# Straight code instead of loops, and a new order of work in the opening of a four-layer kernel

## The chip, the cores and the metric

The kernel runs on one core of a Trainium2 chip. The metric is the device time of one execution in microseconds (us), lower is better. The engines are TensorE (PE: matmuls, and PEld: its weight loads), VectorE (DVE), ScalarE (ACT), GpSimd (POOL) and SyncE (SP, which issues the transfers here). Each engine works through its own program in order; semaphores tie them together.

## The reference

Four batches of 256 rows x 256 columns pass through four layers, each added to its input. The rows of a batch depend on nothing of another batch.

```python
x = x + L0_xattn(layernorm(x), gate_up, down)        # per batch: weights [256,256] and ctx [256,128]
x = x + L0_ffn(layernorm(x), w1, w2, w3)             # ternary weights, hidden 704
x = x + L1_xattn(layernorm(x), ctx, mask, Wq, Wk, Wv, Wo)   # 16 heads, 8 kv heads, 256 keys
x = x + L1_ffn(layernorm(x), router, sh_*, r_*)      # 1024 shared + 128 routed, all fp32

# L0_xattn: a quantized expert; each of its two linears is
s = sqrt(max(max|x|, eps) / max(max|w|, eps))        # one per column
xs, ws = x / s, w * s
x_q, w_q = round(xs / x_scale), round(ws / w_scale)  # x_scale, w_scale: row maxima / 127
out = x_q @ w_q.T * x_scale * w_scale.T
# and between them silu(gate) * up

# L0_ffn: w -> clip(round(w / mean|w|), -1, 1) for w1, w2, w3
y = (sigmoid(x @ w1.T) * (x @ w2.T)) @ w3.T
```

## The kernel before, in words

**Splits.** Products in fp32 are made from a high and a low part of each operand (`split_mm`: high x high, high x low, low x high). Everything that enters such a product is split: ScalarE writes the rounded high part, and VectorE or GpSimd subtracts it from the original for the low part. The ternary layer needs the split of its activations only.

**Prepared weights.** Wq and Wk are multiplied once into 16 matrices, Wo and Wv likewise. This is done in 16 units: `prep_unit(k)` on TensorE, `prep_hi(k)` on ScalarE, `prep_lo(k)` on VectorE. Two banks of PSUM take turns, and `prep_unit(k)` waits for `prep_lo(k - 2)`. The units are strewn over the opening, between the steps of batch 0.

**The opening (up to about 82.7 us).** Batch 0 goes through its quantized expert (`q_...`), its ternary layer (`bit_...`) and the norm ahead of attention (`lna`). For the expert, the chain is: statistics and `lnq_apply`, transposes `q_turn_x0`, column maxima, ratios (`q_ratio0`), powers on GpSimd (`q_roots`), diagonals (`q_spread_diagonals`), a matmul that spreads them over the partitions (`q_spread`, piece 0), scaling, row maxima and scales, rounding, transposes (`q_turn_rounded`, piece 1), bf16 copies (`q_bf`), the product (piece 2), dequantization, the gate (`q_tanh`, `q_sigmoid`, `q_gate_up`, `q_act`), and the same once more for the second linear (pieces 3 to 6, `s = 1`). Beside it run the prepared weights, the means of the ternary weights (`magnitudes`, a matmul, `ternary_scales`), their rounding (VectorE multiplies and clips w1 and w2, GpSimd multiplies w3) and the conversion to fp32r, the norms of the other batches' inputs (`xn_next`, transposed by `q_turn_next`, so that their column maxima are known early), and the splits of the feed-forward weights: six units `ffn_weights_hi` of 1152 columns on ScalarE, four `ffn_weights_lo` on GpSimd and two on VectorE.

**A batch.** `batch(b)` runs the 16 heads of batch b's attention. For head h TensorE transposes probabilities (`turn_probs(h)`), makes `queries(h + 4)`, `scores(h + 2)`, `project(h - 1)` and `mix(h)`; ScalarE does `mix_hi(h - 1)`, `probs_hi(h)`, `exps(h + 2)`; VectorE `mix_lo(h - 1)`, `row_inverses(h + 1)`, `probs_lo(h)`, `row_minima(h + 2)`; GpSimd `normalise(h + 1)`. Beside the heads the next batch's expert is computed in pieces placed by head, then its ternary layer and norm during this batch's feed-forward layer, and at its end the next batch's first two heads are begun. `q_take(b + 1)` copies the next batch's four scale columns to `sis` at head 0.

**Loops.** Every engine runs `batch(b, False)` for b = 0, 1, 2 in a hardware loop (`Fori`), with waits against values held in registers, and then `batch(3, True)` as straight code. I call the place where one batch's code ends and the next begins a seam.

## Time and profile before

| | |
|---|---|
| runs of the kernel | 458.97, 459.12, 461.33 us; median 459.12 |
| profiled execution | span 458.8 us from first to last instruction, 9176 instructions |
| busy time | TensorE 396.4 us, VectorE 308.7, ScalarE 226.8, GpSimd 183.3 |
| transfers | 16.71 MB, nearly all in the first 46 us, at 208 to 352 GB/s |
| chain that ended last | TensorE 53%, VectorE 19%, ScalarE 10%, "issue" 7%, GpSimd 6% |
| mean granted TensorE clock | 0.967 of full speed |

The span is what the stages below add up to. The profiled execution's own time is not given apart from the span; the runs' median stands 0.3 us above it. Busy time of TensorE counts overlapping matmuls once, and a busy engine need not be at its peak.

### The profile page before, as it was taken

Reading aid. Unit: us, or ns where it says so; the run is one execution under the profiler, and the core shown is the slowest. Engines: PE = TensorE matmul, PEld = TensorE weight load, DVE = VectorE, ACT = ScalarE, POOL = GpSimd, SP = SyncE. Lnnn points to the kernel's source line nnn. Section 1 sums busy time; section 2 is a strip of 40 time slices with the busy share of each in tenths; the row PEclk is TensorE's granted clock in tenths of the full one; section 3 lists DMA queues with packets and bytes.
Section 4 is the critical chain, followed back from the end, with each engine's and each line's share of the span. In section 5 each row is a group of like instructions: output and inputs, shape, how many; then the busy total and the mean of one; then the engine's idle time right before and its main releaser. Section 6 shows DMA issues by size and latency. Waiting matters only on the chain.

```text
span 458.8 us, 9176 instructions
## 1 busy us (share of the span) xinstructions
PE 396.4 (86%) x3034; PEld 370.7 (81%) x3034; DVE 308.7 (67%) x929; ACT 226.8 (49%) x622; POOL 183.3 (40%) x300
## 2 busy tenths in 40 slices
PE   0668746699989997999989997999899989998596
PEld 0547645599988997999979996999789989997495
DVE  3479777697786656778765757878765666765343
ACT  0276564356664343566644345565643356664132
POOL 2235284734463332354534333635633332332031
PEclk9977997899999999899999999999999999999799
DMA  7997001000000001100000002000000000000000
GB/s 208 352 342 287 1 1 47 2 2 1 1 1 1 1 1 47 28 0 0 1 0 0 0 1 73 1 0 1 0 0 0 1 23 1 2 2 0 1 1 23
DMA packets 15073, 16.71 MB, mean 36 GB/s; under 512 B 1536, under 2 KB 14016, under 8 KB 15040
## 3 DMA queue, kind: packets, MB, share of 16 engines
q1 hardware_dynamic: 15040, 16.33, 11.0%
q8 instruction: 13, 0.21, 0.2%
q14 instruction: 20, 0.16, 0.1%
HBM read 15.28 MB, written 1.05 MB: 36 GB/s over the span
## 4 chain that ended last, share of the span: by engine, by line
PE 53%; DVE 19%; ACT 10%; issue 7%; POOL 6%; DMA 2%; SPq 1%; DVEq 0%; POOLq 0%; ACTq 0%
PE bank_s L301 14%; PE bank_u L301 10%; PE bank_qa L301 7%; PE bank_o L301 5%; ACT prob L742 4%; PE bank_pt L301 4%; DVE prob L1327 4%; PE bank_pt L472 3%; DVE pt_lo L1338 2%; DMA wq_raw<-in_wqT 2%; POOL act_lo L1008 2%; POOL prob L1001 2%; PE bank_x L333 2%; PE bank_s L569 2%; PE bank_u L418 2%
## 5 line engine op out<-in xcount | busy, mean ns | idle before, releaser
L1001 POOL TENSOR_SCALAR prob<-prob,row_inv,valid_b 128x256 f32<-128x256 f32 x128 | 71.5, 568 | 83.5 <-DVE row_inv L1334 83.3
L742 ACT ACTIVATE prob<-prob,row_min 128x256 f32<-128x256 f32 x128 | 64.1, 502 | 73.5 <-DVE row_min L1327 73.5
L1338 DVE TENSOR_TENSOR pt_lo<-bank_pt,pt_hi 128x512 fp32r<-128x512 f32 x64 | 44.2, 690 | 16.0 <-ACT pt_hi L708 15.7
L1344 DVE TENSOR_TENSOR ut_lo<-bank_u,ut_hi 128x256 fp32r<-128x256 f32 x64 | 27.0, 422 | 38.0 <-ACT ut_hi L708 37.6
L1327 DVE CUSTOM_DVE_ANT_0 prob<-bank_s,masked 128x256 f32<-128x256 f32 x128 | 48.7, 418 | 3.7 <-PE bank_s L301 3.3
L301 PE MATMUL bank_u<-pt_hi,cx_hi 128*128 128x256 f32 x128 | 38.0, 297 | 10.3 <-DVE pt_lo L1338 10.1
L708 ACT ACTIVATE pt_hi<-bank_pt 128x512 fp32r<-128x512 f32 x64 | 37.6, 587 | 12.7 <-PE bank_pt L472 12.7
L1013 POOL TENSOR_TENSOR act_lo<-act_raw,act_hi 128x256 fp32r<-128x256 f32 x32 | 23.9, 747 | 47.9 <-ACT act_hi L801 47.9
L301 PE MATMUL bank_o<-c_hi,ut_hi 128*128 128x256 f32 x128 | 39.2, 306 | 4.5 <-DVE ut_lo L1344 4.5
L472 PE MATMUL bank_pt<-ident,prob 128*128 128x128 f32 x256 | 39.3, 277 | 3.6 <-POOL prob L1001 3.3
L301 PE MATMUL bank_qa<-xt_hi,a_hi 128*128 128x256 f32 x128 | 40.8, 319 | 0.7 <-DVE qa_lo L1316 0.7
L301 PE MATMUL bank_s<-cxT_hi,qa_hi 128*128 128x256 f32 x128 | 36.8, 287 | 1.7 <-DVE qa_lo L1316 1.7
L472 PEld LDWEIGHTS bank_pt<-ident,prob 128*128 128x128 f32 x256 | 30.0, 142 | 9.0 <-POOL prob L1001 7.5
L801 ACT CAST act_hi<-act_raw 128x256 fp32r<-128x256 f32 x36 | 14.6, 406 | 45.1 <-DVE act_raw L1371 45.1
L301 PE MATMUL bank_qa<-xt_lo,a_hi 128*128 128x256 f32 x128 | 36.1, 282 | 0.0
L301 PE MATMUL bank_u<-pt_hi,cx_lo 128*128 128x256 f32 x128 | 36.1, 282 | 0.0
L301 PE MATMUL bank_u<-pt_lo,cx_hi 128*128 128x256 f32 x128 | 36.0, 281 | 0.0
L301 PE MATMUL bank_s<-cxT_lo,qa_hi 128*128 128x256 f32 x128 | 36.0, 281 | 0.0
L301 PE MATMUL bank_qa<-xt_hi,a_lo 128*128 128x256 f32 x128 | 35.9, 281 | 0.0
L301 PE MATMUL bank_s<-cxT_hi,qa_lo 128*128 128x256 f32 x128 | 35.9, 280 | 0.0
L301 PE MATMUL bank_o<-c_hi,ut_lo 128*128 128x256 f32 x128 | 35.7, 279 | 0.0
L301 PE MATMUL bank_o<-c_lo,ut_hi 128*128 128x256 f32 x128 | 35.7, 279 | 0.0
(234 smaller groups left out, 1304.6 us busy)
## 6 DMA issues: line engine op xcount, KB each, us to landing
wq_raw<-in_wqT SPq DMA_DIRECT2D x4, 512.0 KB, 8.8
wo_raw<-in_wo SPq DMA_DIRECT2D x4, 512.0 KB, 9.5
w_raw<-in_w12T SPq DMA_DIRECT2D x1, 1408.0 KB, 8.8
gate_raw<-in_gateT SPq DMA_DIRECT2D x2, 576.0 KB, 7.7
up_raw<-in_upT SPq DMA_DIRECT2D x2, 576.0 KB, 9.5
down_raw<-in_downT SPq DMA_DIRECT2D x2, 576.0 KB, 11.3
x<-in_x SPq DMA_DIRECT2D x4, 256.0 KB, 4.7
guT<-in_guT SPq DMA_DIRECT2D x4, 256.0 KB, 6.9
```

Of the source, the lines that this page charges most:

```text
L301: last = pe.matmul(out_ap, w, r, start=start and n == 0, stop=stop and n == len(passes) - 1, skip_group_check=True)
L333: pe.matmul(dst[:, 0:w], ones[:, :], dg[:, 0:w // P, :].rearrange("p a c -> p (a c)"), start=True, stop=True).then_inc(S["q_spread"], 1)
L418: last = pe.matmul(bank["u"][:, t * D:(t + 1) * D], half[0:rows, c % 3, t * P:(t + 1) * P], w3[0:rows, c, :], start=(c == 0 and t == 0 and ...
L472: last = pe.transpose(bank["pt"][:, s * T + t * P:s * T + (t + 1) * P], prob[:, h % 2, t, s * P:(s + 1) * P], ident[:, :])
L708: act.activation(dst, src, ACT.Copy, scale=scale).then_inc(done, 1)
L742: last = act.activation(row, row, ACT.Exp, scale=-1.0, bias=row_min[:, h % 2, t:t + 1], accum_out=row_sum[:, h % 2, t:t + 1])
L801: act.copy(act_hi[:, c % 3, :], act_raw[:, c % 3, :]).then_inc(S["ffn_hi"], 1)
L1001: last = pool.tensor_scalar(row, row, row_inv[:, h % 2, t:t + 1], valid_b[:, 0:1], ALU.mult, ALU.mult)
L1013: pool.tensor_tensor(act_lo[:, c % 3, :], act_raw[:, c % 3, :], f32(act_hi[:, c % 3, :]), ALU.subtract).then_inc(S["ffn_lo"], 1)
L1327: last = dve.tensor_tensor_reduce(out=prob[:, h % 2, t, :], in0=src[:, t * T:(t + 1) * T], in1=masked[:, :], scale=1.0, scalar=3.0e38, op0 ...
L1338: dve.tensor_tensor(pt_lo[:, :, :].rearrange("p s t -> p (s t)"), bank["pt"][:, :], f32(pt_hi[:, :, :].rearrange("p s t -> p (s t)")), ALU ...
L1344: dve.tensor_tensor(ut_lo[:, :], bank["u"][:, 0:T], f32(ut_hi[:, :]), ALU.subtract).then_inc(S["u_l"], 1)
```

## The change

1. All `Fori` loops become Python loops: the three looped batches are emitted as straight code on every engine, with waits against constants. `LINKS` and the base of VectorE's self-links go.
2. Loads: the inputs x of batches 1 to 3, w1/w2 and w3 come ahead of the attention weights, whose first three quarters follow; the turned expert weights of batches 1 to 3 come after those.
3. The splits of the feed-forward weights leave the opening. They become twelve units of 576 columns: the high part on ScalarE at heads 1 to 12 of batch 0, the low part, all of it now on GpSimd, at heads 2 to 13.
4. The opening is ordered anew on each engine. TensorE runs pieces 0 and 1 and the ternary means ahead of the first prepared unit. ScalarE begins with an exponential on two numbers, then `xn_next`, the magnitudes, and only then `q_bf(0, 0)`. VectorE makes batch 0's diagonals instead of GpSimd, takes the statistics of batches 1 to 3 behind them, and moves every `prep_lo` later.
5. Rounding of the ternary weights (multiply and add) goes from VectorE and GpSimd to ScalarE, in place, with a bias tile `magic`.
6. Small edits: `q_roots` is one instruction instead of two, `q_take` is gone and the diagonals read `root0`, the ratios take fewer steps, and the inverse of the weights' maxima is made ahead.

The core of the diff (the parts that only rename or drop `isinstance` are left out):

```diff
-FFN_UNITS = 6
-FFN_LO_POOL, FFN_LO_DVE = (0, 1, 3, 5), (2, 4)
+FFN_LOADS = 6
+FFN_UNITS = 2 * FFN_LOADS
...
 # SyncE
-            attention_weights(0)
             for b in range(1, NB):
                 sp.dma_start(x[:, b, :, :], x_rows(x_in, b)).then_inc(S["x_in"], 16)
             sp.dma_start(w12_raw[:, :, :], w12T_in.rearrange("(k p) n -> p k n", p=P)).then_inc(S["w12_in"], 16)
-            attention_weights(1)
...
+            attention_weights(0)
+            attention_weights(1)
+            attention_weights(2)
             for b in range(1, NB):
                 turned_expert_weights(b, "guT_in")
-            attention_weights(2)
             attention_weights(3)
...
 # TensorE, the opening
             q_turn_x0()
+            q_piece(0, 0)
+            q_piece(1, 0)
+            pe.wait_ge(S["abs_done"], 4)
+            pe.matmul(bank["u"][:, 0:4], ones[:, :], gsum[:, :], start=True, stop=True).then_inc(S["gamma_mm"], 1)
+            q_piece(2, 0)
             prep_unit(0)
-            q_piece(0, 0)
             prep_unit(1)
+            q_piece(3, 0)
             prep_unit(2)
-            q_piece(1, 0)
             prep_unit(3)
-            q_piece(2, 0)
+            q_piece(4, 0)
             prep_unit(4)
             prep_unit(5)
-            q_piece(3, 0)
-            pe.wait_ge(S["abs_done"], 4)
-            pe.matmul(bank["u"][:, 0:4], ones[:, :], gsum[:, :], start=True, stop=True).then_inc(S["gamma_mm"], 1)
-            q_piece(4, 0)
+            q_piece(5, 0)
             prep_unit(6)
+            q_piece(6, 0)
             prep_unit(7)
-            q_piece(5, 0)
+            q_turn_next()
             prep_unit(8)
-            q_piece(6, 0)
-            q_turn_next()
+            bit_turn(0)
             prep_unit(9)
             prep_unit(10)
-            bit_turn(0)
-            prep_unit(11)
             pe.wait_ge(S["w12_ready"], 2)
...
-            with pe.Fori(0, NB - 1) as b:
+            for b in range(NB - 1):
                 batch(b, False)
...
 # ScalarE, the opening
+            act.activation(warm[:, :], ones[:, 0:2], ACT.Exp)
+            act.wait_ge(S["lnq_shift"], 1)
+            ... six xn_next (moved up)
             act.wait_ge(S["w12_in"], 16)
             magnitudes(w12[:, :, 0:BIT], w12_raw[:, :, 0:BIT], 0)
...
+            q_bf(0, 0)
+            q_wscale(0, 0)
+            prep_hi(0)
+            q_tanh(0)
+            prep_hi(1)
+            act.wait_ge(S["gamma_inv"], 1)
+            ternary_round12(0)
+            ternary_round12(1)
+            prep_hi(2)
+            ternary_round3()
+            prep_hi(3)
             prep_hi(4)
             prep_hi(5)
...
 # ScalarE and GpSimd, attention of batch 0
+                    if b == 0 and 1 <= h <= FFN_UNITS:
+                        ffn_weights_hi(h - 1)
...
+                    if b == 0 and 2 <= h < FFN_UNITS + 2:
+                        ffn_weights_lo(h - 2)
...
 # VectorE, the opening
             q_ratio0(0, 1)
-            q_take(0)
             q_ctx_amax(0)
-            prep_lo(0)
+            q_spread_diagonals0(0)
+            dve.wait_ge(S["x_in"], 16 * (NB - 1))
+            link(lnq_stats_of([1, 2, 3]))
+            lnq_variances(range(1, NB))
             q_scaled_w(0, 0)
...
             q_round_w0(0)
-            prep_lo(1)
-            prep_lo(2)
-            q_bf_w(0)
...
             dve.wait_ge(S["lnq_pow"], 2)
             ... lnq_shift
+            q_bf_w(0)
             ternary_scales()
-            prep_lo(4)
-            prep_lo(5)
+            q_dequant(0, 0).then_inc(S["q_hs"], 1)
+            prep_lo(0)
+            q_sigmoid(0)
+            prep_lo(1)
+            q_ratio1(0)
+            prep_lo(2)
+            q_spread_diagonals0(1)
+            prep_lo(3)
             q_scaled_w(0, 1)
...
             q_round_w0(1)
-            prep_lo(6)
-            ternary(0)
-            prep_lo(7)
-            ternary(1)
+            prep_lo(4)
+            ternary12_clip()
             q_dequant(0, 1).then_inc(S["q_out"], 1)
             q_residual0()
+            ln_stats_of(0, "lnb")
+            prep_lo(5)
+            ln_apply(0, "lnb")
+            prep_lo(6)
+            ternary3_clip()
+            prep_lo(7)
+            ln_lo(0, "lnb", xt_hi, xt_lo)
             prep_lo(8)
```

## Rows read from the trace of the kernel before

**Rows 1.** The page, busy time, share and instructions of each engine:
```profile
PE 396.4 (86%) x3034; PEld 370.7 (81%) x3034; DVE 308.7 (67%) x929; ACT 226.8 (49%) x622; POOL 183.3 (40%) x300
```

**Rows 2.** Busy time of each engine by stage; then clock, DMA share, GB/s:
```profile
62.20:82.70 20.50, 10.88 (x69) 9.54 (x69) 17.36 (x36) 10.56 (x20) 14.05 (x9) 0.83 0.10 28
82.70:180.70 98.00, 92.65 (x735) 87.71 (x735) 69.73 (x215) 49.35 (x145) 42.97 (x72) 0.98 0.01 2
180.70:277.30 96.60, 91.78 (x732) 87.01 (x731) 67.86 (x217) 49.58 (x145) 40.73 (x71) 0.98 0.03 9
277.30:373.10 95.80, 90.88 (x733) 86.20 (x731) 67.95 (x218) 49.56 (x145) 40.70 (x71) 1.00 0.03 9
```

**Rows 3.** Timeline at the seams between batches: start, length, engine, what [idle before]:
```profile
82.40 2.59 DVE L1196 COPY sis<-root 128x4 f32 x1
...
182.28 0.17 DVE L1196 COPY sis<-root 128x4 f32 x1 [1.56 <-issue]
...
279.79 0.39 PE L301 MATMUL bank_u<-pt_hi,cx_hi 128*128 128x256 f32 x1 [2.17 <-DVE pt_lo L1338]
...
373.76 0.39 PE L301 MATMUL bank_u<-pt_hi,cx_hi 128*128 128x256 f32 x1 [0.40 <-DVE pt_lo L1338]
```

**Rows 4.** Timeline of the opening, batch 0's chain:
```profile
9.65 1.37 POOL L936 TENSOR_TENSOR root<-ratio,half_exp 128x2 f32<-128x2 f32 x2 [3.68 <-DVE ratio L1189]
...
11.41 1.42 POOL L958 TENSOR_SCALAR dg<-ident,sis 128x128 f32<-128x128 f32 x4 [0.39 <-DVE sis L1196]
...
15.00 1.91 PE L333 MATMUL bank_x<-dg,ones 128*128 128x512 f32 x2
...
17.82 0.74 DVE L1221 TENSOR_TENSOR qw<-gu,bank_x 128x256 f32<-128x256 f32 x2
...
23.92 0.60 ACT L721 ACTIVATE qT<-bank_x 128x512 bf16<-128x512 f32 x1 [3.50 <-PE bank_x L344]
...
34.85 0.48 DVE L1221 TENSOR_TENSOR qw<-cx,bank_x 128x128 f32<-128x128 f32 x2 [0.52 <-PE bank_x L333]
...
47.56 0.66 PE L309 MATMUL bank_x<-ident,xn 128*128 128x128 f32 x4 [1.56 <-DVE xn L1141]
...
49.72 0.36 PE L301 MATMUL bank_s<-xt_hi,w 128*128 128x256 f32 x1 [0.64 <-DVE xt_lo L1147]
...
62.24 0.69 DVE L1293 TENSOR_TENSOR x<-bank_u,x 128x512 f32<-128x512 f32 x1 [2.12 <-PE bank_u L418]
```

**Rows 5.** Statistics (timeline) and two lines of ScalarE: min/median/max ns, first, last:
```profile
29.00 0.74 DVE L1156 BATCH_NORM_STATS2 lnq_stats<-x 128x6 f32<-128x256 f32 x2
...
L873 ACT ACTIVATE xn_next<-x,lnq_shift,lnq_rstd x6: 596/597/598, 32.6 to 35.1; 128x256 f32<-128x256 f32 x6
...
L851 ACT ACTIVATE w<-w_raw x4: 405/1311/1380, 27.0 to 31.3; 128x1408 fp32r<-128x1408 f32 x2, 128x1280 fp32r<-128x1280 f32 x1, 64x256 fp32r<-64x256 f32 x1
```

**Rows 6.** The page, DMA issues: count, KB each, us to landing:
```profile
x<-in_x SPq DMA_DIRECT2D x4, 256.0 KB, 4.7
```

**Rows 7.** Layer norm and weight splits by line: min/median/max ns, first, last:
```profile
L1141 DVE TENSOR_SCALAR xn<-x,ln_mv,ln_rstd x24: 400/411/2698, 46.8 to 429.9; 128x256 f32 x18, 128x256 f32<-128x256 f32 x6
...
L1090 POOL TENSOR_TENSOR gate_lo<-gate_raw,gate_hi x2: 2616/2634/2652, 61.7 to 65.1; 128x1152 fp32r<-128x1152 f32 x2
...
L846 ACT CAST gate_hi<-gate_raw x2: 1147/1153/1159, 60.5 to 61.5; 128x1152 fp32r<-128x1152 f32 x2
```

**Rows 8.** Timeline in the attention of a looped batch:
```profile
288.28 0.51 ACT L742 ACTIVATE prob<-prob,row_min 128x256 f32<-128x256 f32 x1 [1.44 <-DVE row_min L1327]
...
291.57 0.51 ACT L742 ACTIVATE prob<-prob,row_min 128x256 f32<-128x256 f32 x1 [0.96 <-DVE row_min L1327]
...
319.57 1.42 POOL L976 TENSOR_SCALAR qw<-qw,qrecip 128x128 f32<-128x128 f32 x4 [2.59 <-DVE qrecip L1240]
320.98 1.09 POOL L1001 TENSOR_SCALAR prob<-prob,row_inv,valid_b 128x256 f32<-128x256 f32 x2
...
322.12 0.66 PE L472 MATMUL bank_pt<-ident,prob 128*128 128x128 f32 x4 [0.26 <-POOL prob L1001]
```

More of the change, by code:

```diff
@@ L55 @@
 SCALE = float(DH) ** -0.5
-LINKS = 29
 ATT_UNITS = 2 * PAIRS
@@ L213, in f32, with ffn_part @@
             return ap.bitcast(F32)
-        def ffn_unit(u, tensors):
-            which, half = u // 2, u % 2
-            t = tensors[which]
-            if which < 2:
-                return t[:, half, :]
-            n = FFN_CHUNKS * D // 2
-            return t[:, :, :].rearrange("p c d -> p (c d)")[:, half * n:(half + 1) * n]
+        def ffn_part(u, tensors, parts):
+            which, part = u // parts, u % parts
+            t = tensors[which]
+            n = ND * FFN // parts
+            flat = t[:, :, :].rearrange("p k n -> p (k n)" if which < 2 else "p c d -> p (c d)")
+            return flat[:, part * n:(part + 1) * n]
+        def ffn_unit(u, tensors):
+            return ffn_part(u, tensors, FFN_UNITS // 3)
         block = ctx.enter_context(nc.Block())
@@ L231, in expert_weights @@
             def expert_weights(b):
-                if not (isinstance(b, int) and b == 0):
+                if b > 0:
                     sp.wait_ge(S["q_rounded"], 2 * b)
@@ L901, in _ @@
                 if c == 0:
+                    prep_hi(11)
+                if c == 1:
                     prep_hi(12)
-            for u in range(3):
-                ffn_weights_hi(u)
             prep_hi(13)
@@ L917, in _ @@
             queries_hi(0, 1)
-            with act.Fori(0, NB - 1) as b:
+            for b in range(NB - 1):
                 batch(b, False)
@@ L977, in q_round @@
                                               ALU.mult, ALU.add)
-                if part == 1 or (isinstance(b, int) and b == 0):
+                if part == 1 or b == 0:
                     last.then_inc(S["q_rounded"], 1)
@@ L1101, in _ @@
             normalise(0, 0)
-            ffn_weights_lo(FFN_LO_POOL[-1])
-            with pool.Fori(0, NB - 1) as b:
+            for b in range(NB - 1):
                 batch(b, False)
@@ L1190, in q_ratio0, with q_spread_diagonals0 @@
                 last.then_inc(S["q_ratio0"], 1)
-            def q_take(b):
-                if isinstance(b, int):
+            def q_spread_diagonals0(s):
+                if s == 0:
                     dve.wait_ge(S["q_roots"], 1)
-                dve.tensor_copy(sis[:, :, :], root0[:, :, b, :]).then_inc(S["q_sis"], 1)
+                    columns = [root0[:, i, 0, k:k + 1] for i in range(2) for k in range(ND)]
+                else:
+                    dve.wait_ge(S["q_root"], 1)
+                    columns = [sis[:, i:i + 1] for i in range(2)]
+                hold()
+                for j, column in enumerate(columns):
+                    last = dve.tensor_scalar(dg[:, j, :], ident[:, :], column, 1.0, ALU.mult, ALU.mult)
+                last.then_inc(S["q_diag"], 1)
             def q_ratio1(b):
@@ L1443, in before @@
                 def before(h):
-                    if last:
-                        return
-                    if h == 0:
-                        q_take(nxt)
-                    elif h == 7:
+                    if not last and h == 7:
                         q_sigmoid(nxt)
@@ L1633, in _ @@
             queries_lo(0, 1)
-            ffn_weights_lo(FFN_LO_DVE[1])
-            dve.wait_ge(S["q_roots"], 2)
-            start = links["n"]
-            with dve.Fori(0, NB - 1) as b:
-                links["base"], links["n"] = b * LINKS + start, 0
+            for b in range(NB - 1):
                 batch(b, False)
-                assert links["n"] == LINKS, links["n"]
-            links["base"], links["n"] = start + (NB - 1) * LINKS, 0
             batch(NB - 1, True)
```

198 lines of the change are left out of this document (85 added, 113 removed).

## The prediction

> **What bounds the kernel now.** I read the page first. TensorE is busy 86% of the span, VectorE 67%, ScalarE 49%, GpSimd 40% [rows 1]. That is an average over stages with different limits, so the second view was the table of stages [rows 2]: an opening up to 82.7 us, three batches of 98.0, 96.6 and 95.8 us that run in a loop, and a last batch outside it. TensorE is 94 to 95% busy in the three looped batches and only 53% in the stretch from 62.2 to 82.7. The change works on the opening, on the first batch and on the seams between batches, so those were read instruction by instruction.
>
> The seams: when a looped batch begins, VectorE does nothing for 1.56 us although its inputs are there (the row says "issue"), and the first mixing matmul of TensorE comes after a gap of 2.17 us. At the seam into the last batch, which is already straight code, the same gap is 0.40 us [rows 3]. The loop therefore costs 1.8 us at a seam.
>
> The first seam has another cause too. A copy of four numbers, `q_take` at line 1196, takes 2.59 us there against 0.17 in a later batch [rows 3]; GpSimd is in the middle of its last weight split, line 1090. The same happens at the layer norm ahead of batch 0's attention: each of the two instructions of line 1141 takes 2.7 us, against a median of 0.41, as long as each of GpSimd's splits (2.6) that run beside them [rows 7]. TensorE waits for both.
>
> **The change, part by part.** All times below are positions in the profiled execution, whose span is 458.8 us; the median of the runs is 0.3 above it, and the forecast keeps that distance.
>
> *Batch 0's opening, first half: no gain at the point that counts.* Up to the spread of the scales the new order is faster. The two powers become one (1.37 us to about 0.7), and the four diagonals go from GpSimd (1.42 us) to VectorE, whose small instructions of this kind take about 0.2 each: the diagonals are ready near 10.9 instead of 12.8. The spread (1.91 us) no longer stands behind a weight product, so it ends near 12.9 instead of 16.9 [rows 4]. VectorE now takes the statistics of the other batches first, 6 x 0.37 + 0.7 = 2.9 us [rows 5] from 10.9, if those rows of x have landed (issued at 3.8 to 5 us and 4.7 to landing [rows 6], so by about 10), and starts scaling at 13.9 instead of 17.8: 3.9 ahead. But the shift of the other batches' norm is emitted only after rounding, at about 18.1, and ScalarE's queue now holds six `xn_next` (3.05 us in all) and four sums of magnitudes (4.4 us) ahead of `q_bf(0, 0)` [rows 5]. Behind them `q_bf` starts at 18.2 + 3.1 + 4.4 = 25.7; before it started at 23.92 [rows 4]. The chain is 1.8 late instead of 4 ahead. The weights of the ternary layer are issued right behind those rows of x and are not what it waits for.
>
> *Second half: later.* `q_tanh` now stands behind `prep_hi(0)`, which waits for a weight product that TensorE starts only after `q_product`: +1. `prep_lo(2)` stands ahead of the diagonals and `prep_lo(3)` ahead of the second scaling, and both wait for ScalarE behind the three rounding passes that moved to it (2 x 1.4 + 1.7 us, sized by the magnitudes [rows 5]): the second scaling starts near 39.1 instead of 34.85 [rows 4], 4.2 late. The clip of VectorE is now the only pass there (the multiply pass of 1.9 us is gone), which gives back 2: the layer norm's transpose could go at 49.5 instead of 47.56. TensorE, though, holds `prep_unit(7)`, twelve transposes and `prep_unit(8)` ahead of it, 3.4 us from 48.7, and `prep_unit(10)`, ahead of the ternary layer, waits for `prep_lo(8)`, which VectorE issues after `ln_lo`. The ternary layer begins near 55.9 instead of 49.72 and ends its residual at 67.8 instead of 62.24 [rows 4]: **+5.5**. The bounds: 0, if these waits overlap where I have added them, and +8, with cold TensorE all along.
>
> *The splits leave the opening.* The norm ahead of attention loses 2 x (2.70 - 0.41) = **-4.6** [rows 7]. `ctx_split_lo`, the inverse and the ratios now stand ahead of `ln_lo` (+0.4) and the split of `up_lo` no longer delays the first minima (-0.2): **+0.2**. The first transposes of probabilities come near 82.4 instead of 81.3.
>
> *The first seam.* Without the blocked copy, the loop entry and GpSimd's late diagonals, the second head starts as at the straight seam, 2 us after the first mixing matmul. Before, TensorE ran at half clock from about 87 to 91 (0.98 over that batch [rows 2]). Together **-4.4** (bounds -3 and -5).
>
> *The splits beside batch 0's attention.* Twelve pieces of 576 columns each: on ScalarE 0.6 us (half of 1.15), on GpSimd 1.4 (half of 2.65, plus the fixed part) [rows 7]. GpSimd is 42% busy in that batch, so there is room for 17 us, but not at every place. Two steps: (a) A head's cycle runs over exp on ScalarE, the high part of the mix behind it, VectorE's low parts and minima, and back to exp: 288.28 to 291.57, 3.29 us, and that equals TensorE's work for a head [rows 8]. A piece of 0.6 behind the exps lengthens it to 3.9. Heads in which TensorE also has a quantization piece are longer already and absorb it; about six do not: 6 x 0.5 = 3. (b) In five places `ffn_weights_lo` stands between a late step of the next batch and the next head's normalisation: after the rounding at heads 3 and 10, after `q_gate_up` at 6, after `q_residual` at 12 and after `power` at 13. Head 10 shows how tight this is: rounding from 319.57, normalisation at 320.98, the transposes at 322.12 straight behind it after an idle of 0.26 [rows 8]. Each costs up to 1.4, and about 1.0 beyond what (a) already costs: +5. Sum **+8**, bounds +3 (GpSimd hidden, only (a)) and +10.
>
> Here a rule bears on the size. The rows show VectorE's instruction waiting for one whole instruction of GpSimd, twice in a row, 2.7 us each [rows 7]. The Trainium skill, "SBUF — State Buffer", section "Who interferes with whom", says that the two engines share a port pair under an exclusive lock, and that whoever comes second waits for the full instruction; by this rule the trace agrees, and pieces of half the size bound each wait to 1.4. With that rule the sigmoid at head 7 and the norm at head 14 carry about 1.2 each of the sum above; if the engines only shared the rate, those would vanish and the result would be 2.4 lower.
>
> *Straight code.* Two seams inside the loop at 2.17 - 0.40 = 1.77 each, and the diagonals of the next batch are done before the seam instead of on its path: **-3.8** for both. The batch from 180.7 shows a clock of 0.98 and is 0.8 longer than the next, which has 1.00 [rows 2]; with no gap of 2 us at its head I take **-0.8** (bounds 0 and -1). Waits against constants instead of registers: heads in the last, straight batch also take 3.3 us, so nothing.
>
> The smaller edits (one power for two, fewer links in the ratios, the early table load, `q_take` gone in the looped batches) lie beside TensorE's work, and are worth nothing; with that cover gone they would give 0.3 us a batch.
>
> Sum: +5.5 - 4.6 + 0.2 - 4.4 + 8 - 3.8 - 0.8 = +0.1. Span 458.9, time about **459.2**; I say 459.
>
> **The rivals.** *The pieces are hidden* (faster). For it: GpSimd and ScalarE are idle more than half of that batch, and a late head may be caught up in the heads that TensorE bounds. Against it: the idle of 0.26 and the cycle of 3.29. With +3 for +8 the time is 454; if the opening also loses only 2, it is 451. It holds from the point where the pieces cost under 5.5. *The waits of the new opening pile up* (slower): the ternary layer starts after 58 and the pieces cost 10. For it: `prep_lo` steps in VectorE's queue ahead of the chain make the chain wait for ScalarE's whole queue. The price is +2.5 + 2 = 463.5; it decides once the ternary layer begins after 58.3. *TensorE's clock falls in batch 0's attention*: its gaps there grow. A dip like those of the looped batches, 0.98 over 98 us, costs 2 us [rows 2], to 461. Against it: the last batch has gaps in each head. *Straight code brings nothing at the seams*, because the 1.56 us are not the loop's: +4, to 463; the seam at 373 speaks against it.
>
> **How the numbers follow.** Within 0.5% of before (2.3 us, about what a measurement of this kernel can tell from no change) lies the forecast, with 0.37. The pieces hidden, or the opening less late than added up: 0.36, all of it faster. The waits piling up 0.17, the clock alone beyond the bound 0.05, no gain at the seams 0.05: 0.27 slower. Range for 8 in 10: 451.5 to 465; the likeliest case alone is 456.8 to 461.4.
>
> **What would show it.** The start of the first ternary matmul (55.9; right if 53 to 58) and `q_bf(0, 0)` near 25.7 behind ScalarE's sums; line 1141 at 0.4 us each ahead of attention; a seam gap near 0.4; heads 2 to 4 of batch 0 at 3.9 us instead of 3.3; normalisations of heads 5, 8, 12, 14, 15 directly behind a split on GpSimd. The prediction is wrong if the first seam comes before 78 us, or if batch 0 from its first transposes to the next seam is not longer than the batches behind it by 6 to 9 us.

## The result, and the profile after

The changed kernel takes 464.52 us (median of 4 runs, 463.67 to 465.59); the kernel before, beside it, 459.05 (458.67 to 461.33). The ratio is 1.0118, with a 95% interval of 1.0077 to 1.0159: 1.2% slower, 5.5 us above the forecast of 459.0, inside its range.

The profiled execution of the changed kernel took 463.87 us and has a span of 462.1. The page's line of busy times (against [rows 1]):

```profile
PE 395.1 (85%) x3034; PEld 368.7 (80%) x3034; DVE 299.1 (65%) x927; ACT 233.1 (50%) x633; POOL 182.1 (39%) x299
```

VectorE lost 9.6 us of work and ScalarE gained 6.3, yet the span grew: busy time says nothing here. The stages, each batch cut at its first transposes of probabilities (columns as in [rows 2], where the cuts lie 1 to 2 us behind these):

```profile
62.20:83.00 20.80, 13.58 (x97) 11.92 (x95) 13.50 (x41) 8.18 (x21) 7.02 (x9) 1.00 0.11 28
83.00:183.80 100.80, 93.08 (x731) 87.06 (x732) 67.00 (x207) 56.66 (x157) 58.47 (x86) 1.00 0.00 1
183.80:278.10 94.30, 90.93 (x732) 86.39 (x731) 67.57 (x215) 49.75 (x145) 40.81 (x72) 1.00 0.03 10
278.10:372.50 94.40, 90.93 (x733) 86.36 (x731) 67.58 (x215) 49.65 (x145) 39.89 (x69) 1.00 0.04 10
372.50:462.10 89.60, 75.64 (x592) 72.11 (x590) 48.16 (x154) 39.68 (x118) 23.09 (x39) 0.94 0.02 7
```

From first transposes to first transposes batch 0 is 3.6 us longer than before, and the next two are 2.3 and 1.3 shorter. GpSimd has 15.5 us more to do in batch 0 (58.47 against 42.97). The opening, from the timeline (against [rows 4]):

```profile
10.22 0.88 DVE L1210 TENSOR_SCALAR dg<-ident,root 128x128 f32<-128x128 f32 x4 [0.48 <-POOL root L954]
...
13.80 0.75 DVE L1237 TENSOR_TENSOR qw<-gu,bank_x 128x256 f32<-128x256 f32 x2
...
17.87 3.06 ACT L880 ACTIVATE xn_next<-x,lnq_shift,lnq_rstd 128x256 f32<-128x256 f32 x6 [15.58 <-DVE lnq_shift L1570]
...
25.20 0.58 ACT L723 ACTIVATE qT<-bank_x 128x512 bf16<-128x512 f32 x1
...
37.03 0.48 DVE L1237 TENSOR_TENSOR qw<-cx,bank_x 128x128 f32<-128x128 f32 x2
...
46.98 2.04 PE L649 MATMUL bank_o<-wo_raw,wvT 128*128 128x256 f32 x4 [4.19 <-DVE c_lo L1525]
...
47.08 0.73 DVE L1146 TENSOR_SCALAR xn<-x,ln_mv,ln_rstd 128x256 f32<-128x256 f32 x2 [0.24 <-POOL ln_rstd L949]
...
52.91 0.60 PE L312 MATMUL bank_x<-ident,xn 128*128 128x128 f32 x4
...
56.55 0.36 PE L304 MATMUL bank_s<-xt_hi,w 128*128 128x256 f32 x1
...
68.95 0.69 DVE L1309 TENSOR_TENSOR x<-bank_u,x 128x512 f32<-128x512 f32 x1 [2.13 <-PE bank_u L421]
...
71.87 0.74 DVE L1146 TENSOR_SCALAR xn<-x,ln_mv,ln_rstd 128x256 f32<-128x256 f32 x2 [0.22 <-POOL ln_rstd L949]
...
83.03 0.66 PE L475 MATMUL bank_pt<-ident,prob 128*128 128x128 f32 x4 [1.46 <-POOL prob L1020]
```

The reader should see three things. Batch 0's chain is 4.0 us ahead when the scaling begins (13.80 against 17.82) and 1.3 behind at the bfloat16 copy (25.20 against 23.92). The norm of the ternary layer is done at 47.8, 0.3 later than before, but is turned only at 52.91: TensorE first waited 4.19 us for VectorE's subtraction of unit 5, then ran unit 7, twelve transposes and unit 8, at half of its clock (1.2 GHz) from 45.9 to 52.7. And the norm ahead of attention (71.87) takes 0.74 us for its two instructions, where each had taken 2.7 [rows 7].

**Where the time went.** The easiest ruler is the transposes of probabilities, one group for each of the 64 heads. The table gives the start of head 0's in batch 0; then the distance from head 0 to head 1 in batches 0 / 1 / 2 (the seam); from head 1 to head 15 in batch 0 (in batches 1 and 2 it is 50.3 to 50.5 in every kernel); from head 15 to the next batch's head 0, mean of three (the feed-forward stretch); and from the last head 15 to the end. The kernels below the first two are the experiments, told further down.

| kernel | head 0 | seams | heads 1 to 15, batch 0 | feed-forward stretch | end | span |
|---|---|---|---|---|---|---|
| before | 81.32 | 7.31 / 7.82 / 6.85 | 51.30 | 38.51 | 37.11 | 458.8 |
| after | 83.03 | 3.92 / 5.02 / 5.03 | 57.82 | 38.98 | 38.80 | 462.1 |
| e1, straight code alone | 80.88 | 7.17 / 5.27 / 5.27 | 50.83 | 38.52 | 37.08 | 454.0 |
| e2, the same, tiles 64 bytes on | 80.82 | 6.45 / 5.26 / 5.26 | 50.30 | 38.97 | 38.12 | 454.8 |
| e13, the same, tiles 128 bytes on | 78.24 | 6.44 / 5.27 / 5.27 | 50.43 | 38.61 | 38.37 | 451.8 |
| e3, after, tiles as before | 85.41 | 3.92 / 5.03 / 5.02 | 57.83 | 38.59 | 38.26 | 462.9 |
| e4, old opening, pieces in attention | 75.86 | 3.93 / 5.27 / 5.27 | 57.43 | 38.47 | 37.07 | 451.9 |
| e5, after, GpSimd's pieces first | 83.59 | 3.93 / 5.02 / 5.03 | 55.39 | 38.97 | 38.80 | 460.3 |
| e6, and ScalarE's pieces first | 83.28 | 3.93 / 5.02 / 5.03 | 51.27 | 38.99 | 38.81 | 455.9 |
| e7, e4 with both | 74.36 | 3.92 / 5.27 / 5.27 | 51.69 | 38.51 | 37.80 | 445.5 |
| e9, after, product earlier | 81.55 | 3.93 / 5.02 / 5.02 | 57.77 | 38.99 | 37.56 | 459.4 |
| e10, after, turn earlier | 79.95 | 3.91 / 5.02 / 5.02 | 57.77 | 38.96 | 38.62 | 458.6 |
| e11, after, opening mended | 78.76 | 3.93 / 5.03 / 5.02 | 57.77 | 38.97 | 38.90 | 457.9 |
| e12, e11 with e6's places, tiles as before | 78.10 | 3.92 / 5.03 / 5.04 | 51.26 | 38.50 | 38.33 | 449.0 |

Two rows can be subtracted term by term: what the table leaves out, the heads of batches 1 and 2 and those of the last batch (50.8 to 51.1 us), is the same to 0.3. Differences under 1 us in the first and the last column are not evidence by themselves. Stretches at half clock lie at other places, and add up to other lengths, in each execution. The ternary layer's residual stands at 62.24, 61.02, 61.75 and 61.52 us in before, e1, e2 and e13, whose openings have the same order, so a term of the opening is good to 1 or 2 us.

### The profile page after: what moved, and what is told of

It is laid out like the page before. It is cut to its first block, busy times and chain, and to the rows that moved or that the text cites. A ratio compares the mean times of both kernels' runs of the same rounds, so it can differ in the third digit from the quotient of the medians.

```text
span 462.1 us, 8508 instructions
## 1 busy us (share of the span) xinstructions
PE 395.1 (85%) x3034; PEld 368.7 (80%) x3034; DVE 299.1 (65%) x927; ACT 233.1 (50%) x633; POOL 182.1 (39%) x299
## 4 chain that ended last, share of the span: by engine, by line
PE 46%; DVE 23%; ACT 17%; POOL 7%; issue 6%; DMA 1%; DVEq 0%; POOLq 0%
PE bank_s L304 12%; PE bank_u L304 9%; ACT prob L744 7%; DVE prob L1343 6%; PE bank_qa L304 5%; PE bank_pt L304 4%; PE bank_o L304 3%; PE bank_pt L475 3%; POOL prob L1020 3%; DVE pt_lo L1354 2%; DVE ut_lo L1360 2%; ACT ut_hi L710 2%; PE bank_s L571 2%; PE bank_u L421 2%; DVE rowmax L1251 1%
## 5 line engine op out<-in xcount | busy, mean ns | idle before, releaser
L1354 DVE TENSOR_TENSOR pt_lo<-bank_pt,pt_hi 128x512 fp32r<-128x512 f32 x64 | 44.2, 691 | 15.6 <-ACT pt_hi L710 15.1
L475 PE MATMUL bank_pt<-ident,prob 128*128 128x128 f32 x256 | 39.1, 275 | 6.9 <-POOL prob L1020 6.6
```

The source lines that it names most:

```text
L475: last = pe.transpose(bank["pt"][:, s * T + t * P:s * T + (t + 1) * P], prob[:, h % 2, t, s * P:(s + 1) * P], ident[:, :])
L1354: dve.tensor_tensor(pt_lo[:, :, :].rearrange("p s t -> p (s t)"), bank["pt"][:, :], f32(pt_hi[:, :, :].rearrange("p s t -> p (s t)")), ALU ...
```

## The experiments

Times and ratios stand beside the kernel before, run in turn on the same chip; e1 to e4 share a chip, e5, e6, e9 and e10 another, and e7, e11, e12 and e13 a third, where the kernel before took 458.74, 459.05 and 459.61 us.

**e1: straight code alone.**

```diff
-            with pe.Fori(0, NB - 1) as b:        # and on the other engines
+            for b in range(NB - 1):
```

> The kernel before with its five hardware loops written out, and nothing else. Theory A (the loop's entry on VectorE costs a seam, everything else in the loops is free): the gap of TensorE at the seams at 180 and 277 falls from 2.2 to 0.4 us and the second head starts 1.8 to 2.8 us earlier at each, so 3.6 to 5 us faster than before, near 455. The blocked copy at the first seam stays. Rival B (straight code makes every matmul of the feed-forward layer slower, 0.120 us instead of 0.118 apart, through its instruction fetch): the same gain at the seams, but 0.45 us given back in each feed-forward stretch and over 1 in the tail, so 457.

455.82 us (450.27 to 457.26), ratio 0.9899 (0.9845 to 0.9952). Theory A holds; the feed-forward stretches stay at 38.52 us, so that rival B falls. The two seams behind batch 0 fall from 7.82 and 6.85 to 5.27 us, and the idle time ahead of the first mixing matmul is what the straight seam had [rows 3]:

```profile
180.39 0.38 PE L301 MATMUL bank_u<-pt_hi,cx_hi 128*128 128x256 f32 x1 [0.47 <-DVE pt_lo L1338]
...
274.61 0.38 PE L301 MATMUL bank_u<-pt_hi,cx_hi 128*128 128x256 f32 x1 [0.47 <-DVE pt_lo L1338]
```

**e2: the same with 64 bytes between two tiles.** The changed kernel has three small tiles where the one before had one; every tile behind them lies 64 bytes later. Nothing reads or writes the two tiles added here.

```diff
+        shift0, shift1 = sb("shift0", [P, 1]), sb("shift1", [P, 1])
         rowmax = sb("rowmax", [P, 4])
```

> As e1_straight, with two unused tiles of four bytes that move every later tile up by 64 bytes, as the new small tiles of the change do. Theory A (the place of the tiles sets the pace of the matmuls in the feed-forward layer): matmuls on yt_hi and act_hi take 282 ns instead of 278 and the stretch from the last head of a batch to the next batch's first is 38.98 us instead of 38.5: 1.5 to 2.5 us slower than e1_straight. Rival B (the pace comes from the straight code or from elsewhere): the same time as e1_straight within 0.5 us, and the same pace.

456.9 us, ratio 0.9955 (0.9923 to 0.9988). Each feed-forward stretch is 38.97 instead of 38.52 us, as theory A has it; the medians differ by 1.1 us, less than expected and too little to count. **e3** takes the shift out of the changed kernel:

```diff
-        sis = sb("sis", [P, 2])
-        magic = sb("magic", [P, 1])
-        warm = sb("warm", [P, 2])
+        small = sb("small", [P, 5])
+        sis, magic, warm = small[:, 0:2], small[:, 2:3], small[:, 3:5]
```

> The changed kernel with its three small tiles in one, so that every later tile lies where it lay before. Theory A (place of the tiles): the feed-forward stretches return to 38.5 us and the tail loses about 1 us, so 462 to 463 against 464.5. Rival B (not the place): 464.5, and stretches of 38.98.

463.67 us, ratio 1.0097 (1.0062 to 1.0132). The stretch is 38.59, nearly what it was before the change. Its opening happened to be 2.4 us longer, with 3.4 us more at half clock, so that the total shows little of it. **e13** shifts by 128 bytes instead:

```diff
+        shift0, shift1, shift2, shift3 = (sb(f"shift{i}", [P, 1]) for i in range(4))
         rowmax = sb("rowmax", [P, 4])
```

> The kernel before with straight code and four unused tiles of 32 bytes ahead of the row maxima, so that every tile behind them lies 128 bytes later. The same with two such tiles, 64 bytes, had 38.97 us from a batch's last head to the next batch's first where none had 38.52. Theory (what counts is where a row of a tile begins within 128 bytes): 38.5 again. Rival (any shift of these tiles against the ones ahead of them costs, or the bank of the tiles by a coarser measure): 38.9 or more.

455.55 us, ratio 0.9924 (0.9897 to 0.9951), stretch 38.61: most of the loss is gone, as the theory has it, but 0.1 us stays that it doesn't explain. One group of 64 matmuls shows the pace, in the kernel before, after, and in e2, e13 and e3 in this order (busy us, mean ns of one):

```profile
L301 PE MATMUL bank_u<-down_hi,act_lo 128*128 128x256 f32 x64 | 17.8, 278 | 0.0
```
```profile
L304 PE MATMUL bank_u<-down_hi,act_lo 128*128 128x256 f32 x64 | 18.1, 282 | 0.0
```
```profile
L302 PE MATMUL bank_u<-down_hi,act_lo 128*128 128x256 f32 x64 | 18.1, 282 | 0.0
```
```profile
L302 PE MATMUL bank_u<-down_hi,act_lo 128*128 128x256 f32 x64 | 17.9, 280 | 0.0
```
```profile
L303 PE MATMUL bank_u<-down_hi,act_lo 128*128 128x256 f32 x64 | 17.8, 278 | 0.0
```

So the place of tiles alone costs 0.46 us a batch here: 1.4 over the three stretches, and 0.5 once more in the last batch. The runs' times cannot resolve 2 us; the stretches can, since those of one kernel agree to 0.1.

**e4: the old opening, straight code, pieces in batch 0's attention as in the changed kernel.** The loads, the opening and the tiles are those of before, except that the splits of the feed-forward weights are gone from the opening:

```diff
-            ffn_weights_lo(FFN_LO_POOL[0])       # and the other five, and six ffn_weights_hi
...
+                    if b == 0 and 1 <= h <= FFN_UNITS:      # ScalarE, behind the exps
+                        ffn_weights_hi(h - 1)
...
+                    if b == 0 and 2 <= h < FFN_UNITS + 2:   # GpSimd, last in the head
+                        ffn_weights_lo(h - 2)
```

> Straight code and the twelve pieces beside batch 0's attention exactly as in the change, with the opening's old order of work and loads. Theory A (the pieces cost 7 to 8 us in batch 0's attention wherever they come from; the norm ahead of it gains 4.6 and the first seam 2.4 to 4.4; the new opening loses 5.5): heads 1 to 15 of batch 0 take 57.8 us instead of 51.3, the norm's two instructions 0.4 us each, and the time is about 459 + 7.5 - 4.6 - 3 - 4 = 455. Rival B (the pieces only cost because the new opening leaves batch 0 with other things late): heads 1 to 15 take 52 to 53 us and the time is near 449.

452.75 us (451.86 to 455.08), ratio 0.9868 (0.983 to 0.9906), 2.3 below theory A's time; heads 1 to 15 take 57.43, as it says, and rival B falls. Against e1: head 0 comes 5.0 us earlier, the first seam is 3.2 shorter, heads 1 to 15 take 6.6 more. The changed kernel differs from e4 in the shift and in the new opening, loads, moved rounding and small edits included: head 0 at 83.03 instead of 75.86. In medians of runs taken in turn on one chip, e3, which has no shift either, lies 10.9 us above e4. **The new opening is the costly part of the change;** which of its edits costs what is not told apart here.

**e5 and e6: the pieces at other places.** e5 moves GpSimd's piece ahead of the late step in five heads:

```diff
                     if h + 1 < H:
                         normalise(b, h + 1)
+                    if b == 0 and h in (3, 6, 10, 12, 13):
+                        ffn_weights_lo(h - 2)
```

> The changed kernel with one thing moved: in batch 0's attention, at heads 3, 6, 10, 12 and 13, GpSimd does its piece of the feed-forward weights directly behind the normalisation, ahead of the next batch's quantisation step of the same head, where it stood behind it. Theory (the pieces cost because one of GpSimd's, 1.4 us, is in its queue ahead of a normalisation that TensorE soon waits for): the heads that run 5.2 to 5.9 us in the changed kernel (4 to 5, 5 to 6, 11 to 12) come down by 1 to 2 us each, batch 0's 15 head periods together from 57.8 to 53 or 54 us, and the whole is some 4 us (0.9%) below the changed kernel's 464.5. Rival (the pieces cost because ScalarE's part, ahead of the next head's exponentials, is late): GpSimd's order changes nothing, the 15 periods stay at 57 to 58 and the time within 0.3% of the changed kernel's.

461.66 us, ratio 1.0057 (1.0036 to 1.0079). The rival falls. The distance from head 1 to head 15 (for which the expectations have "15 periods") falls from 57.82 to 55.39, less than the theory's 53 to 54: heads 4 to 5 and 11 to 12 come down from 5.42 and 5.87 to 3.88 and 4.48, but 5 to 6 goes up from 5.18 to 5.89. How a piece costs, in the changed kernel at head 5:

```profile
100.73 1.42 POOL L1037 TENSOR_TENSOR gate_lo<-gate_raw,gate_hi 128x576 fp32r<-128x576 f32 x1
102.14 1.09 POOL L1020 TENSOR_SCALAR prob<-prob,row_inv,valid_b 128x256 f32<-128x256 f32 x2
...
103.29 0.66 PE L475 MATMUL bank_pt<-ident,prob 128*128 128x128 f32 x4 [1.40 <-POOL prob L1020]
```

TensorE's idle 1.40 us is about the piece's 1.42; with the piece moved, in e5, this head is 1.54 shorter. e6 moves ScalarE's pieces too:

```diff
+                    if b == 0 and 1 <= h <= FFN_UNITS:
+                        ffn_weights_hi(h - 1)
                     if h + 2 < H:
                         exps(b, h + 2, ...)
-                    if b == 0 and 1 <= h <= FFN_UNITS:
-                        ffn_weights_hi(h - 1)
```

> As the run before it, and besides ScalarE does its piece (0.8 us) ahead of the exponentials of two heads on, in the time in which it waits for their row minima, where it stood behind them. Theory (both engines' pieces delay the chain from scores to turned probabilities, each by its place alone): the 15 head periods of batch 0 come to 50.5 to 52 us, as in batches 1 to 3, and the time to about 458 us, some 6 to 7 below the changed kernel. Rival (the engines have no idle time of a length that takes a piece, so that it costs wherever it stands): the periods stay above 55 us and the time above 462.

457.05 us (456.61 to 458.63), ratio 0.997 (0.9949 to 0.9991). Heads 1 to 15 take 51.27 us: the theory holds, and the rival falls. ScalarE's piece, 0.66 us in both kernels, now lies in the idle time ahead of the exponentials, and 0.88 us of that time is left (ScalarE in e6):

```profile
98.58 0.66 ACT L851 CAST gate_hi<-gate_raw 128x576 fp32r<-128x576 f32 x1
100.12 0.51 ACT L745 ACTIVATE prob<-prob,row_min 128x256 f32<-128x256 f32 x1 [0.88 <-DVE row_min L1346]
```

**e9: the product let through in the new opening.**

```diff
+            q_bf(0, 0)                           # ScalarE, behind xn_next
             act.wait_ge(S["w12_in"], 16)
             magnitudes(..., 0)
+            q_wscale(0, 0)
             magnitudes(..., 1)
+            q_tanh(0)
...
             q_piece(2, 0)                        # TensorE, moved ahead of the means
             prep_unit(0)
             prep_unit(1)
             pe.wait_ge(S["abs_done"], 4)
```

> The changed kernel with the opening's first product let through: ScalarE turns the rounded operands to bfloat16 (0.58 us) directly behind the six normalised tiles of batches 1 to 3 and ahead of the four sums of ternary weights' magnitudes (4.4 us), TensorE's matmul for those sums goes behind the product and two weight-product units, and VectorE's four small scale operations behind the second ratio. Theory (batch 0's chain in the new opening stands 4.3 us on ScalarE behind work that is not its own, and that delay passes on to the ternary layer): the bfloat16 copy at 21 instead of 25.2 us, the second scaling at about 33 instead of 37.1, and the first transposes of probabilities 3 to 4 us earlier than 83.0; the time about 461. Rival (the end of the opening is set by something else, the units of weight products that stand in TensorE's queue between 47 and 53 us, or the loads): the second scaling comes 4 us earlier, but the first transposes stay within 1 us of 83.

462.2 us, ratio 1.0069 (1.0049 to 1.009). Neither theory nor rival as written: head 0 came 1.5 us earlier. The product ran at 21.61 instead of 25.83 and the second root was ready 3.8 us earlier, but the second scaling began at 36.95, as in the changed kernel. The trace names what holds it, in VectorE's queue; GpSimd's root was there from 30.0:

```profile
34.10 0.69 DVE L1525 SCALAR_TENSOR_TENSOR a_lo<-bank_qa,a_hi 128x512 fp32r<-128x512 f32 x1 [3.63 <-ACT a_hi L710]
34.71 0.47 DVE L1210 TENSOR_SCALAR dg<-ident,sis 128x128 f32<-128x128 f32 x2
...
29.28 0.71 POOL L964 TENSOR_TENSOR sis<-ratio,half_exp 128x2 f32<-128x2 f32 x1 [2.50 <-DVE ratio L1220]
```

Unit 2's subtraction stands ahead of the diagonals and waits for ScalarE, whose copy of unit 2 stands behind 3 us of ternary rounding. The 4 us were won at one wait and lost at the next.

**e10: the turn let through.**

```diff
-            prep_unit(7)
-            q_turn_next()
-            prep_unit(8)
-            bit_turn(0)
+            q_turn_next()
+            prep_unit(7)
+            bit_turn(0)
+            prep_unit(8)
...
             ternary12_clip()
+            prep_lo(5)
             q_dequant(0, 1).then_inc(S["q_out"], 1)
```

and `ln_hi` ahead of `prep_hi(8)`, `ln_lo` ahead of `prep_lo(7)`.

> The changed kernel with the last stretch ahead of the ternary layer reordered and nothing else: VectorE subtracts unit 5's split ahead of the dequantisation it waits for (not behind the statistics), TensorE transposes the later batches' tiles ahead of unit 7 and turns the normalised tile ahead of unit 8, and ScalarE and VectorE split the turned tile ahead of units 8 and 7. Theory (the turned tile waits in TensorE's queue: normalised at 47.8 us, turned only at 52.9, because unit 7 ahead of it waited until 47.0 for VectorE's subtraction of unit 5, and the clock was at half there): the turn at 48 us, the ternary layer's first matmul at 52 to 53 instead of 56.5, first transposes of probabilities at 79 to 80 instead of 83.0, the time about 461. Rival (the opening is bound by the whole of the work in it, and a unit moved is a unit waited for later): the layer starts earlier but the first transposes stay within 1 us of 83.

461.3 us, ratio 1.0059 (1.0038 to 1.008). The turn of the norm moved from 52.91 to 48.51, the ternary layer's first matmul from 56.55 to 53.08 and head 0 from 83.03 to 79.95, as the theory has it. Unit 7 (first row; TensorE in e10) ran at 45.26 in 1.03 us instead of at 46.98 in 2.04:

```profile
45.26 1.03 PE L649 MATMUL bank_o<-wo_raw,wvT 128*128 128x256 f32 x4
48.51 0.66 PE L312 MATMUL bank_x<-ident,xn 128*128 128x128 f32 x4 [2.22 <-DVE xn L1146]
```

The half clock that the changed kernel had from 45.9 to 52.7 is not there in this execution (between 41 and 46 us TensorE was busy for 4.21 us, against 1.47), and part of the 3.1 us is that.

**e11: the whole new opening mended; e12: with e6's places and the tiles packed.** e11 is e9 and e10 together, with the turn of the norm ahead of unit 7 too, and:

```diff
-            prep_lo(2)
-            q_spread_diagonals0(1)
-            prep_lo(3)
+            q_spread_diagonals0(1)
+            prep_lo(2)
             q_scaled_w(0, 1)
...
             q_piece(4, 0)
-            prep_unit(4)
-            prep_unit(5)
             q_piece(5, 0)
+            prep_unit(4)
...
-            prep_unit(9)
-            prep_unit(10)
...
 # beside the ternary layer
+                if c < 4:
+                    prep_unit(9 + c)
```

> The changed kernel with its opening alone reordered: the product let through as in the run with the early product, the second spreading diagonals on VectorE ahead of the subtraction of unit 2 (there it stood 4.5 us behind it, at 34.7 with its factors ready at 30.0), piece 5 of the quantised chain ahead of units 4 and 5, the later batches' transposes and the turn of the normalised tile ahead of unit 7, and units 9 to 12 beside the ternary layer's first four chunks. Theory (in the new opening the chain is held at each place where a unit's split stands ahead of it in some engine's queue, and nowhere else): the second scaling at 33 us instead of 37, the turn at about 44, the ternary layer's first matmul at 47 to 49 instead of 56.5, first transposes of probabilities at 74 to 76, time 455 to 457. Rival (behind the layer the attention needs all sixteen units, and their total, not the chain, sets the first transposes): the layer starts at 49 or earlier, and the transposes come no earlier than 79.

458.61 us (457.74 to 459.78), ratio 0.9989 (0.9966 to 1.0013). The chain is now as early as expected (second scaling at 31.95), the transposes are not (e11):

```profile
43.66 0.66 PE L312 MATMUL bank_x<-ident,xn 128*128 128x128 f32 x4 [1.96 <-DVE xn L1139]
...
47.03 0.56 PE L304 MATMUL bank_s<-xt_hi,w 128*128 128x256 f32 x1
...
63.91 0.69 DVE L1302 TENSOR_TENSOR x<-bank_u,x 128x512 f32<-128x512 f32 x1 [2.61 <-PE bank_u L421]
...
78.76 0.65 PE L475 MATMUL bank_pt<-ident,prob 128*128 128x128 f32 x4 [1.46 <-POOL prob L1013]
```
```profile
58.00:64.00 6.00, 3.26 (x15) 2.43 (x15) 2.73 (x6) 1.81 (x5) 2.11 (x3) 0.80 0.00 0
64.00:70.00 6.00, 5.33 (x20) 4.22 (x20) 4.79 (x15) 2.71 (x7) 0.70 (x1) 0.63 0.00 0
```

The layer starts 9.5 us earlier than in the changed kernel, but head 0 only 4.3. The layer now carries four units instead of two, and 6.8 us at half clock lie at its end and in the norm behind it (clock 0.80 and 0.63). Of the 5.2 us that are lost again, 4.5 lie inside the layer (16.9 us from its first matmul to its residual instead of 12.4). It was at half clock for its last 2.3 us only, so most of that must be the units' (an estimate; no run has the units without the clock). So the rival has a large share, though its bound of 79 is missed by 0.2: with the chain let through, the units are left over and come due later.

> The run before it with the pieces placed as in the runs that hid them, and with the three small tiles packed into one, so that the tiles behind them lie where they lay in the kernel before. Theory: the run before it less 6 us for the pieces and less 1.5 to 2 us for the place of the tiles (38.5 instead of 39.0 us from the last head of a batch to the first of the next), about 447 to 449. Rival (the parts overlap: a shorter opening brings a wait for the loads, or a dip of the clock in the place of a stall): the sum is missed by 3 us or more.

450.68 us (449.86 to 451.68), ratio 0.981 (0.9782 to 0.9837): 7.9 below e11, where the sum of parts was 7.5 to 8. The parts add up, though the total is 1.7 above the expected range, because e11 already was.

**e7: the old opening, straight code, pieces at e6's places.**

> The opening and the tiles of the kernel before, straight code, and the twelve pieces in batch 0's attention at the places that hid them in the changed kernel (batch 0's 15 head periods 51.3 us there, 57.8 with the pieces behind). Theory (opening, pieces and seams add up, each with its own size): 452.75 less the 6 us of the pieces, about 446 to 447, 2.7% below the kernel before. Rival (with the opening shorter, the loads of the feed-forward weights come too late for pieces that start at the second head): the pieces wait for their loads and the time stays at 450 or above.

448.19 us (447.72 to 448.48), ratio 0.975 (0.9725 to 0.9775), the fastest of all, 2.5% below the kernel before. The theory's 446 to 447 is missed by 1.2 us, the rival falls: the last of these loads landed at 44.8 us, and the first piece began at 80.2. The heads gave 5.7 against e4 (51.69 instead of 57.43), the ratio 1.2%, or 5.4 us. And e12 against e7, with the same places of the pieces and no shift, says that even the mended new order is no gain: head 0 at 78.10 against 74.36, and 2.5 us in the medians.

## Why the prediction was wrong, point by point

The sum of the forecast against the two profiled spans, by the table above and the row at 68.95:

| term | forecast | measured |
|---|---|---|
| opening, to the ternary layer's residual | +5.5 | 68.95 - 62.24 = +6.7 |
| from there to head 0 (norm unblocked) | -4.6 + 0.2 | 14.08 - 19.08 = -5.0 |
| first seam | -4.4 | -3.4 |
| pieces beside batch 0's heads | +8 | +6.5 |
| two seams and the clock | -3.8 - 0.8 | -2.8 - 1.8 = -4.6 |
| three feed-forward stretches | 0 | +1.4 |
| last batch and end | 0 | +1.7 |
| sum | +0.1 | +3.3 |

**The step that failed is the sum's silence on the feed-forward stretches and the end,** +3.1 of the 3.2 by which it is off. The text lets all work that the diff leaves alone keep its pace. It did not, in three ways:

- *The place of the tiles, 1.9.* Three small tiles stand where one was, and e2, e3 and e13 show that this alone makes a stretch 0.46 us longer, 1.4 for three. The last batch has such a stretch too: from its head 15 to the end of its last matmul e9, with the shift, takes 34.0 us, and e1, without it, 33.55, with a stretch at half clock at nearly the same place in both.
- *The clock in the last batch, about 0.6.* Behind the last head 15 TensorE has 3.8 us without work, and in each execution a stretch at half clock follows. It is 6.8 us long in both kernels (428.7 to 435.5 before, 431.6 to 438.4 after), but counted from head 15 it ends at 13.8 before and at 15.1 after, amid TensorE's work. The last matmul ends at 33.6 before and 34.7 after: 1.1 more, of which the tiles are 0.45. The clock was at half again for the last 3 us of after, but the last matmul had ended at 458.0, so this costs nothing.
- *The last store, 0.6.* From its issue to the end of the span it takes 2.6 us before and 3.2 after (2.6 in ten of the fourteen traces here, 3.1 to 3.5 in the other four):

```profile
456.23 0.41 SPq L249 DMA_DIRECT2D out_x<-x  x1
```
```profile
458.92 0.39 SPq L252 DMA_DIRECT2D out_x<-x  x1
```

The first is shown by experiments; the other two are read from single executions, and other executions of the same last batch (e9, with an end of 37.56) have neither.

**Luck.** The other four terms look good as a sum only because their errors cancel: the opening +1.2, the stretch to head 0 -0.6, the first seam +1.0, the pieces -1.5. At the first seam the mixing matmul came 2.25 us sooner behind head 0 and the second head 1.1 sooner behind that, 3.4 together and not 4.4.

**The base failed too.** The forecast counted from a span of 458.8 and put 0.3 between span and time. The runs of the kernel before that lie beside the experiments have 1.7 to 1.9 us between the two. So the profiled execution of before, whose own time is not on record, was one of about 460.6, 1.5 above its median, and that of after, 463.9, is 0.6 below its own. These 2.1 and the 3.2 above are the distance from the sum's 459.2 to 464.5. A single span was taken for a typical one; the kernel before varies from 454.2 to 461.3 us.

**Most positions were right.** `q_bf` at 25.20 (forecast 25.7), second scaling 37.03 (39.1, too late by 2), ternary layer 56.55 (55.9), residual 68.95 (67.8), head 0 at 83.03 (82.4), line 1141 (now 1146) at 0.37 each, the seams at 0.4 us. Heads 2 to 4 took 3.3, 3.7 and 3.9 where 3.9 was forecast for each. GpSimd was 44% busy in the first looped batch (42.97 of 98.0 in [rows 2]), not 42. What was not seen is how much of the opening's cost could have been left out. The splits that left it give 4.6 at the norm, and the new order takes that back: with the splits gone and the old order kept, head 0 comes at 75.86 (e4), 7.2 us earlier than in the changed kernel. The sum set +5.5 beside -4.6 and went on.

**The pieces** cost by their place, as argued under (b): 1.42 us of GpSimd is 1.40 us of TensorE's idle time at head 5. The size, +8, was 1.5 too much. With GpSimd's five pieces moved (e5) 2.4 went, with ScalarE's 4.1 more (e6), so (a) was the larger part, though the split forecast was 3 and 5. (ScalarE's alone were not moved.) The rival in which the pieces are hidden had the right remark, that the engines are idle more than half of that batch; it only holds when the pieces are put into the idle time.

**VectorE behind GpSimd.** In the changed kernel the norm of head 14 took 1.37 us for two instructions against 0.74, beginning at 142.54 beside a piece of 142.01 to 143.44. By the rule of the Trainium skill, "SBUF — State Buffer", section "Who interferes with whom", the trace agrees: VectorE waits for the rest of GpSimd's instruction. The sigmoid of head 7 took 0.29: it began at 112.87, 0.1 us ahead of the piece, and was not held. The 1.2 put on each of the two was too much: 0.6 and 0.

**Straight code** brought 4.1 of the 4.6 in the table: e1, where it was the only change, takes the two seams from 7.82 and 6.85 to 5.27, and the rival against it falls. The other 0.5 came with one of the smaller edits or with the new opening: these seams are 5.02 or 5.03 in every kernel that has both and 5.27 in e4 and e7, which have neither. The sum had put the smaller edits at nothing. Which edit it is was not tried.

## What to carry to other kernels

Price an edit against the best version of the rest, not against the kernel as it stands. Here three edits were worth -1.0% (straight code, e1), some -0.3% (splits out of the opening, even badly placed: e4's 0.9868 against e1's 0.9899, not clear of the noise) and +2.3% (the new opening, e3's 1.0097 against e4's 0.9868), and the sum hid this. A helper's work costs by its place in the queue, so put it where the engine waits anyway, ahead of the wait and not behind it. And in an opening with a chain and fill-in work, look on every engine for fill-in that itself waits and stands ahead of the chain; mending one such place (e9) only shows the next.

## What the runs showed of the hardware

**The place of tiles changes the pace of matmuls.** Moving tiles by 64 bytes made a 128x256 matmul of the feed-forward layer 282 ns instead of 278, and the stretch 38.97 us instead of 38.51; by 128 bytes it was 280 ns and 38.61. In the attention it went the other way: heads 1 to 15 of batch 1 took 50.29 us in e2 and 50.42 in e1. Which operand is the one, and why, was not tried.

**Whether a short instruction is held by a long one can hang on a few tenths of a microsecond.** e1 and e13 have the same code but for the place of tiles, and head 0 came at 80.88 and 78.24. In e1 both instructions of VectorE's norm ahead of attention waited for GpSimd's splits, 5.32 us; in e13 GpSimd stood for 0.43 us between two splits, VectorE's second instruction ran in that gap, and the two took 2.69. That is 2.63 of the 3.1 us by which e13 is shorter from the residual to head 0. The clock may have the rest: behind 61 us e1 was at half for 13.7 us, e13 for 3.4 and again 3.4 (rows of e1, then of e13):

```profile
63.94 5.32 DVE L1141 TENSOR_SCALAR xn<-x,ln_mv,ln_rstd 128x256 f32<-128x256 f32 x2 [0.23 <-POOL ln_rstd L930]
```
```profile
64.76 2.69 DVE L1142 TENSOR_SCALAR xn<-x,ln_mv,ln_rstd 128x256 f32<-128x256 f32 x2
...
67.42 2.63 POOL L1091 TENSOR_TENSOR up_lo<-up_raw,up_hi 128x1152 fp32r<-128x1152 f32 x1 [0.43 <-ACT up_hi L847]
```

**The clock at a given place is not a property of the kernel.** e3 and the changed kernel are again the same but for the place of tiles. Ahead of the ternary layer the changed kernel was at half clock (1.2 GHz) from 45.9 to 52.7 us, and e3 from 41.5 to 45.0 and from 48.4 to 55.2. Before that, four matmuls near 29 us, all of unit 1, had taken 1.91 us in e3 and 1.03 in the changed kernel, and the second scaling was 1.2 us later. Head 0 came at 85.41 and 83.03. A difference of 2 us between two openings can be that and no more.
